# Two-layer graph attention on eight cores: groups of key tiles in batches of three, and a different share of the masking

**Trace summary.** The page is one execution under the profiler, slowest core; times in us unless marked ns, Lnnn a source line. Parts: engine busy times, 40 slices in busy tenths (PEclk is TensorE's granted clock), DMA queues, the critical chain, the costliest instruction groups (busy, mean ns, idle before and its releaser), DMA issues.

```text
span 526.5 us, 18946 instructions; the slowest of 8 cores (523.5 to 526.5 us)
## 1 busy us (share of the span) xinstructions
PE 475.3 (90%) x7705; PEld 379.4 (72%) x7705; DVE 478.9 (91%) x604; ACT 416.1 (79%) x541; POOL 42.4 (8%) x48
## 2 busy tenths in 40 slices
PE   6799889999999989667899998999989998999991
PEld 5799889999999989666536665566656665656661
DVE  2685999999999997999889999999999999999995
ACT  4775879999999989999659787887878787756650
POOL 2000000000000000000110021120311103020110
PEclk9999999999999999899999999999999999999996
DMA  7979653010000054133540036140472206000002
GB/s 204 327 223 272 212 169 103 4 22 23 3 22 3 12 172 126 58 83 83 164 159 2 2 82 197 47 161 3 102 220 72 91 9 154 2 1 4 1 2 80
DMA packets 9236, 48.41 MB, mean 92 GB/s; under 512 B 1336, under 2 KB 1336, under 8 KB 6208
## 3 DMA queue, kind: packets, MB, share of 16 engines
q1 hardware_dynamic: 9152, 47.21, 30.0%
HBM read 37.75 MB, written 1.06 MB: 74 GB/s over the span
## 4 chain that ended last, share of the span: by engine, by line
PE 53%; DVE 22%; issue 10%; ACT 6%; DMA 6%; DVEq 1%; POOL 1%; SPq 0%; POOLq 0%; ACTq 0%
PE bank L628 10%; PE bank L654 9%; PE bank L741 8%; DVE mask_space L1343 6%; PE bank L767 6%; PE bank L745 5%; DMA mask_space<-in_xT 5%; PE bank L726 5%; PE bank L780 4%; PE bank L661 3%; DVE x_lo_space L1243 2%; ACT mask_space L925 2%; DVE mask_space L1336 2%; DVE mask_space L1166 1%; DVE mask_space L1159 1%
## 5 line engine op out<-in xcount | busy, mean ns | idle before, releaser
L1006 ACT ACTIVATE mask_space<-bank,shift 128x1024 f32<-128x1024 f32 x128 | 135.7, 1112 | 52.9 <-PE bank L745 48.8
L1343 DVE TENSOR_TENSOR mask_space<-mask_space 128x1024 f16<-128x1024 f32 x128 | 157.7, 1280 | 6.7 <-DVE mask_space L1336 3.8
L925 ACT ACTIVATE mask_space<-src_space,dst_up 128x512 fp8e4<-128x512 f32 x224 | 141.3, 717 | 0.0
L661 PE MATMUL bank<-mask_space 128*128 128x65 f16 x1408 | 119.3, 195 | 6.2 <-DVE mask_space L1166 2.5
L654 PE MATMUL bank<-mask_space 128*128 128x130 f16 x1344 | 109.4, 221 | 11.5 <-DVE mask_space L1166 7.0
L767 PE MATMUL bank<-x_hi_space,mask_space 128*128 128x129 f16 x768 | 93.6, 220 | 9.0 <-DVE mask_space L1343 8.9
L780 PE MATMUL bank<-x_hi_space,mask_space 128*128 128x65 f16 x1024 | 99.1, 192 | 0.0
L628 PE MATMUL bank<-w_space,x_hi_space 128*128 128x128 f16 (+1 forms) x1024 | 91.4, 221 | 3.7 <-DVE x_lo_space L1116 1.4
L654 PEld LDWEIGHTS bank<-mask_space 128*128 128x128 fp8e4 x1344 | 85.3, 98 | 13.0 <-issue 12.9
L780 PEld LDWEIGHTS bank<-x_hi_space,mask_space 128*128 128x128 f16 x1024 | 88.4, 98 | 7.2
L661 PEld LDWEIGHTS bank<-mask_space 128*128 128x128 fp8e4 x1408 | 86.4, 98 | 7.0 <-issue 7.0
(11 more groups left out here) (149 smaller groups left out, 664.1 us busy)
## 6 DMA issues: line engine op xcount, KB each, us to landing
mask_space<-in_xT SPq DMA_DIRECT2D x8, 1024.0 KB, 9.7
hp_space<-in_x2T SPq DMA_DIRECT2D x4, 2048.0 KB, 11.6
hp_space<-in_v SPq DMA_DIRECT2D x3, 2048.0 KB, 10.1
adj_space<-in_adjT SPq DMA_DIRECT2D x5, 1024.0 KB, 6.5
x_lo_space<-x_lo_space SPq DMA_DIRECT2D x16, 256.0 KB, 4.0
mask_space<-x_lo_space SPq DMA_DIRECT2D x16, 256.0 KB, 4.4
X<-in_adjT SPq DMA_DIRECT2D x3, 1024.0 KB, 7.6
src_space<-src_scratch SPq DMA_DIRECT2D x8, 256.0 KB, 4.5
```

The lines of the kernel that those rows point to most:

```text
L661: last = nc.tensor.matmul(to[:, at : at + F1], rows, both[:, o, :], start=(first and o == 0), stop=(m == UNITS - 1), skip_group_check=True,)
L925: last = act.activation(steps[:, n % STEPS, t * IB : (t + 1) * IB], src_bc[:, h % 2, :], ACT.Relu, bias=dst_up[:, jt, h : h + 1], scale=ST ...
L1006: act.activation(E[:, G % RING, :], psS[G % SCORES], ACT.Exp, bias=shift[:, h : h + 1], scale=SCALE).then_inc(e_ready, 1)
L1343: nc.vector.tensor_tensor(plo[:, G % RING, :], E[:, G % RING, :], Ehi[:, G % RING, :], ALU.subtract).then_inc(plo_done, 1)
```

**Old kernel.**

- time, median of 3: 529.54 us
- the profiled execution's own time: 528.03 us
- its span, slowest core: 526.5 us
- TensorE (PE) busy: 475.3 us, 90%
- VectorE (DVE) busy: 478.9 us, 91%
- ScalarE (ACT) busy: 416.1 us, 79%
- chain that ended last: PE 53%, DVE 22%, issue 10%, ACT 6%, DMA 6%
- granted TensorE clock, slowest core: 0.989

**Task.**

```
def _L1_gnn_ref(x1, x2, v, adj):          # 4096 x 512, 8 heads of 64
    scores = jnp.einsum('hnd,hmd->hnm', q, k)          # q from x1, scaled
    scores = jnp.where(adj > 0, scores, NEG_FILL)
    attn = jax.nn.softmax(scores, axis=-1)
    out = jnp.einsum('hnm,hmd->hnd', attn, vv)

x = _layernorm(x + _L0_gnn_ref(x, adj, L0_gnn_W, L0_gnn_a))   # graph attention, then ELU
x = _layernorm(x + _L1_gnn_ref(x, L1_gnn_x2, L1_gnn_v, adj))
```

**Change tried.**

- TensorE's batches hold 3, 3, 3, 3, 2 and 2 of a head's 16 groups, in place of eight times 2. ScalarE takes its exponents and its side work by the same batches.
- In the first three pairs of heads TensorE masks groups 5 and 13 too (14 of 16; group 5 not in the first head). For these, two more tiles of non-edges are made once by VectorE, in `tiles_alone`. In the last pair the share is what it was (10 of 16, and 12 of 16 near the end).
- The squares, splits and norms of keys, the splits of values and the high and low parts of the queries stand at other groups of the pair. The copy of a head's output by ScalarE stands after group 1's batch in place of group 3's. The fourth low part of the values of a head pair moves into the next pair, at s = 4, and the third to s = 1.

```
         def mask_on_pe(G):
-            return G % 4 in (0, 2) or G % 4 == 3 and not ((H - 2) * GROUPS <= G < AG - 8 and G % 8 == 3)
+            last_pair = G >= (H - 2) * GROUPS
+            if G % 4 == 1:
+                return G % GROUPS in ALONE and G > ALONE[0] and not last_pair
+            return not (last_pair and G < AG - 8 and G % 8 == 3)
...
-        KEY_NORMS_AT = (6, 8, 11, 13)
-        KEY_LOW_AT, VALUE_LOW_AT = (16, 19, 20, 22), (26, 28, 31)
+        ALONE = (5, 13)
+        STARTS = (0, 3, 6, 9, 12, 14, GROUPS)
+        BATCHES = [range(h * GROUPS + a, h * GROUPS + b) for h in range(H) for a, b in zip(STARTS, STARTS[1:])]
+        KEY_SQUARE_AT, KEY_NORMS_AT = (4, 6, 9, 12), (6, 8, 11, 15)
+        KEY_HIGH_AT, KEY_LOW_AT = (15, 17, 19, 22), (17, 20, 23, 26)
+        VALUE_HIGH_AT, VALUE_LOW_AT = (25, 28, 30), (29, 31)
...
# TensorE
+                    if G == ALONE[1]:
+                        pe.wait_ge(alone_made, 2)
...
-                for G in range(0, AG + 2, 2):
-                    if G + 2 < AG:
-                        scores(G + 2)
-                    if G:
-                        weigh(G - 2)
-                        weigh(G - 1)
-                    for J in (G, G + 1):
+                for b, batch in enumerate(BATCHES):
+                    if b + 1 < len(BATCHES):
+                        scores(BATCHES[b + 1])
+                    for G in batch:
+                        weigh(G)
+                    for J in batch:
...
-                            if s == 18:
+                            if s == 20:
                                 turn_norms(1) if c == 1 else turn_key_norms(c)
-                            if s == 22:
+                            if s == 23:
                                 turn_norms_back(1) if c == 1 else turn_key_norms_back(c)
...
# ScalarE
-                for G in range(0, AG, 2):
-                    exponent(G)
-                    exponent(G + 1)
-                    for J in (G, G + 1):
+                for batch in BATCHES:
+                    for G in batch:
+                        exponent(G)
+                    for J in batch:
...
-                        if J > GROUPS and J % GROUPS == 3:
+                        if J > GROUPS and J % GROUPS == 1:
                             outputs(J // GROUPS - 1)
...
-                            if s == 22:
+                            if s == 10:
                                 query_high(c)
...
# VectorE
+                def tiles_alone(i):
+                    nc.vector.tensor_tensor(
+                        words(mT_alone[i]), words(edges(ALONE[i])),
+                        words(every[:, 0:IB]).unsqueeze(1).to_broadcast([P, 2, IB // 4]), ALU.bitwise_xor,
+                    ).then_inc(alone_made, 1)
...
+                    if G in (6, 8):
+                        tiles_alone(G // 2 - 3)
...
-                    if c > 1 and s == 2:
-                        value_low(c - 1, 3)
+                    if c > 1 and s in (1, 4):
+                        value_low(c - 1, 2 + s // 4)
...
-                        if s == 16:
+                        if s == 18:
                             key_max(c)
...
-                        if s == 24:
+                        if s == 13:
                             query_low(c)
-                        if s == 20:
+                        if s == 22:
                             norms_over_rows(1) if c == 1 else key_norms_over_rows(c)
```

More of the change, by code:

```diff
@@ L191, in gat_then_attention @@
         mT = view(adj_space, 0, F8, 2, GROUPS // 4, 3, IB)
+        mT_alone = (view(src_space, SUB * 2 * 3 * F * 2, F8, 2, IB), view(adj_space, 2 * UT * IB * 4 - 2 * IB, F8, 2, IB))
         squares = view(adj_space, 3 * GROUPS // 2 * IB, BF16, SUB, D - P)
@@ L330, in gat_then_attention @@
         mT_last = sem("mT_last")
+        alone_made = sem("alone_made")
         norm_chain = sem("norm_chain")
@@ L420, in no_edges @@
         def no_edges(g):
-            return mT[:, :, g // 4, (0, 0, 1, 2)[g % 4], :]
+            return mT_alone[ALONE.index(g)] if g in ALONE else mT[:, :, g // 4, (0, 0, 1, 2)[g % 4], :]
         def unit_edges(m):
@@ L746, in low_scores, with scores @@
                     last.then_inc(s_ready, 1)
-                def scores(G):
-                    for J in (G, G + 1):
-                        high_scores(J)
-                    for J in (G, G + 1):
-                        low_scores(J)
+                def scores(batch):
+                    for G in batch:
+                        high_scores(G)
+                    for G in batch:
+                        low_scores(G)
                 def weigh(G):
@@ L854, in _ @@
                 keep_busy(6)
-                for G in range(2):
+                for G in BATCHES[0]:
                     high_scores(G)
                     low_scores(G)
-                for G in range(0, AG + 2, 2):
-                    if G + 2 < AG:
-                        scores(G + 2)
-                    if G:
-                        weigh(G - 2)
-                        weigh(G - 1)
-                    for J in (G, G + 1):
+                for b, batch in enumerate(BATCHES):
+                    if b + 1 < len(BATCHES):
+                        scores(BATCHES[b + 1])
+                    for G in batch:
+                        weigh(G)
+                    for J in batch:
                         c, s = J // (2 * GROUPS) + 1, J % (2 * GROUPS)
-                        if s == 0 and J < AG:
+                        if s == 0:
                             turn_queries(2 * c - 1)
@@ L1089, in _ @@
                         if c < PAIRS:
[L1090 to L1095, removed]
-                            if s == 22:
+                            if s in KEY_SQUARE_AT:
+                                key_square(c, KEY_SQUARE_AT.index(s))
+                            if s in KEY_HIGH_AT:
+                                key_high(c, KEY_HIGH_AT.index(s))
+                            if s in VALUE_HIGH_AT:
+                                value_high(c, VALUE_HIGH_AT.index(s))
+                            if s == 10:
                                 query_high(c)
```

**After the run.** The edit cost 1.3% of the run time.

The changed kernel is slower, by less than 2%: 1.0127 times the kernel before, 95% interval 1.009 to 1.0165, which is about 536 us beside 529.5 us.

A forecast was written before the change was run, and what follows sets the result against it. TensorE and VectorE were both taken as hardly resting, with TensorE's own work above VectorE's after the change. Savings of 5.1 + 1.5 - 0.5 = 6.1 us gave 523.5 us, range 518.5 to 529.0.

The forecast's parts named there:

- The larger batches let VectorE lag longer before weighing waits for it: In the second layer's pairs, larger batches give VectorE more slack, so most of TensorE's stall should go; pairs of about 60 us.
- the other 3.2 us per pair: In a 61.7 us pair of heads, time beyond TensorE's own 58.5 us, taken as TensorE waiting for VectorE.
- The masks: Eleven maskings move: nearly 13 us off VectorE, 22 mask products of 0.22 us, 4.8 us, onto TensorE.
- 1.7 each: Forecast saving in us for each of the first three pairs of heads, masks and batches together.
- forecast gain of 6.1 us: Whole kernel: 5.1 us from three pairs plus 1.5 from the last, less 0.5 for extra tiles and longer start.
- The gain of fewer switches: On TensorE, 16 of 64 batches go, each dropping a switch of about 0.1 plus 0.1 us; about 3.4 us back.
- The key work is spread: VectorE's key work, spread out, was counted with larger batches as helping remove most of the stall; no size of its own.
- The last pair: Last pair of heads, where only the batches change: about 1.5 us less.
- The way named to no gain: ScalarE's key work behind three exponents holds TensorE 0.3 us in each of 48 batches; with added products, 535 us.

**Why the prediction was wrong.**

**The main cause.** The change did not only make the batches larger, it also let TensorE weigh each batch right behind the scores of the next one, where it had weighed it one batch later. The scores are then 3.6 groups ahead of the weighing in the mean (the lead) and not 4.5; a group is two tiles of 128 keys. With this order in the kernel before, batches of two and only the copy of a head's output moved with it, the kernel took 556.15 us against 527.8 us, and TensorE's waits for VectorE grew from 8.2 to 27.8 us. With batches of three in this order it took 541.6 us and the waits were 18.9 us. With the masks and the key, value and query work moved, and batches and order left as they were, it took 529.25 us, where the whole change takes about 536. In the second layer, on cores whose granted clock was 1.00 through it, moving the masks took 4.5 us off (243.4 to 238.9), the new places of the key, value and query work gave that back (243.1), and the order with its batches added 7.0 (250.1): this is the loss.

**"The larger batches let VectorE lag longer before weighing waits for it": the step that failed.** The prediction looked at the size of the batches and not at the order, which the same lines of the diff change. The old loop weighs a batch only after the scores of the next two. The larger batch gave VectorE less time: in a batch of three the lead is now 5, 4 and 3 groups, in the last batches of a head 4 to 2; before it was always 5 or 4. So the stall was not removed: TensorE waited 8.6 us for VectorE after and 8.2 before, although VectorE had 14 us less to do. The stall was also taken too large: "the other 3.2 us per pair" was a remainder, and in the pair from 319.9 to 381.6 us TensorE was idle 2.15 us before the change (window, length, PE busy, and the other engines):

```profile
319.90:381.60 61.70, 59.55 (x804) 38.27 (x802) 59.71 (x58) 49.32 (x51) 10.88 (x7) 1.00 0.34 104
```

The Trainium skill, Perfetto Trace Analysis, section Optimization Strategy, says that a gap which repeats on the engine that should be saturated can mean too few buffers. The gaps repeat here, at group 11 of the second head of each of the first three pairs (327.13, 390.09 and 453.02 us, 1.41 us each). But the three score buffers and the six exponent buffers were the same before and after; it was the order of use that changed. Whether more buffers would have closed the gaps, no run shows.

**The masks: right.** Eleven maskings were to move from VectorE to TensorE. TensorE was to get 4.8 us more and VectorE 13 us less, and TensorE was to win because its waits go. With the masks moved and nothing else, each batch weighed one batch later as before, the kernel took 523.79 us, 0.85% or 4.5 us less than before, 22 more mask products included. Its waits for VectorE fell from 8.2 to 1.5 us. The first three pairs got 2.4, 1.0 and 1.2 us shorter, where 1.7 each was forecast for masks and batches together. Most of the forecast gain of 6.1 us was thus there to be had from this part alone.

**The gain of fewer switches, 3.4 us forecast (16 batches at 0.2 us are 3.2): no run shows it by itself.** The busy time of TensorE in the second layer was 234.2 us before and 234.2 us with batches of three and the new order alone, though 16 batches were gone. With the masks moved it was 237.0 us in batches of two and the old order, and 236.7 us in the whole change. The score products did get shorter, 127.6 us in all in the whole change against 131.7 with the masks alone, but such products overlap, and the engine's busy time fell by 0.3 us only. A wait may add to the busy time around it: with the new order alone, same products and as many batches, TensorE was busy 3.6 us longer and had 38 waits in place of 19. Against the gain stand waits for exponents, which grew from 0.3 to 1.5 us: a batch of three needs all three score buffers, so its scores wait for the exponents of the batch before.

**"The key work is spread", counted as a help: wrong.** It was only asked whether VectorE's load would be more even, not what waits for its result. The last low part of the keys moved from group 22 to 26 of a pair, and the transfers that stack the keys for the next pair start after it. The chain that ended last, after the change, shows this at the end of the first pair (start us, us, what; SPq issues the transfers):

```profile
324.63 1.23 DVE x_lo_space L1253
325.93 0.46 SPq L523
326.43 0.58 SPq L523
327.05 0.68 SPq L523
327.78 4.71 DMA mask_space<-x_lo_space
332.73 0.82 PE bank L735 x6
```

The last key part ends at 325.9 us, its last transfer lands at 332.5, and only then can TensorE make the next pair's first scores. Before, that part ran from 315.87 us, and no wait for keys showed:

```profile
315.87 1.75 DVE x_lo_space L1243
```

The wait for keys was 2.7 us after the change. With batches of two weighed one batch later as before and the masks moved, it was 6.2 us, and the new places of the key, value and query work turned a ratio of 0.9915 to the kernel before into 1.0035. In the new order these places are not a loss (1.0169 without them, 1.0127 with them, intervals that overlap): without them TensorE waited 10.8 us for VectorE, with them 8.6 us for VectorE and 2.7 us for keys. Why the waits change places like this was not tested.

**The last pair, forecast 1.5 us shorter, was 3.4 us longer** (55.7 to 59.1 us), though no mask moved there. Groups 1, 3, 5, 9, 11 and 13 of its first head are masked by VectorE, and the batches 3, 4, 5 and 9, 10, 11 have two of them each. In that head TensorE waited 0.72, 1.16 and 1.63 us before the last group of three batches (groups 2, 5 and 11). The same pair took 58.3 us with batches and order alone, so 2.6 of the 3.4 us are theirs.

**The way named to no gain** was ScalarE holding TensorE for 0.3 us in each of 48 batches, with 535 us. The time came out near there by luck: waits for exponents were 1.5 us in all, not 14.

What stays open: whether batches of three, weighed one batch later as in the old loop, would gain. That would have up to nine groups between scores and weighing, as many as the three score buffers and the six exponent buffers hold together, and was not tried. Nor was it measured which of the moved places costs or helps, besides the last key part that the waits show.

**What to carry to other kernels.**

In a loop that runs over several engines, write down for each consumer how many steps the producer is ahead, before and after a change; a rewrite of the loop that looks like tidying can cost a stage of the pipeline. Here, with the same work for every engine, 2.5 groups of lead took 5.3% longer than 4.5 (556.15 against 527.8 us), and 3.6 groups, in batches of three, 2.4% longer (541.6 us). And when work is moved to even out an engine's load, follow its result to the one who waits for it: the last piece of a chain that ends in a transfer has to stay early, however busy its engine is there.

**What the runs showed of the hardware.**

VectorE's low parts took longer while GpSimd worked. The timeline of VectorE after, around 475 us, and of GpSimd in the same stretch:

```profile
475.38 5.58 DVE L1353 TENSOR_TENSOR mask_space<-mask_space 128x1024 f16<-128x1024 f32 x4
```

```profile
475.53 1.55 POOL L451 TENSOR_TENSOR gat<-gat,rd 128x256 f32<-128x256 f32 x1 [7.34 <-DVE rd L1523]
477.31 1.44 POOL L454 TENSOR_TENSOR X<-X,gat 128x256 f32<-128x256 f32 x1 [0.23 <-POOL gat L451]
```

Four low parts took 5.58 us here. In the kernel before, four in a row at 296.79 us, where GpSimd had no work, took 4.63 us:

```profile
296.79 4.63 DVE L1343 TENSOR_TENSOR mask_space<-mask_space 128x1024 f16<-128x1024 f32 x4 [0.17 <-DVE mask_space L1336]
```

The same holds all through the layer before the change: the four sets of four beside GpSimd's pair of instructions took 5.58 or 5.59 us (345.00, 406.79, 470.19, 498.14), and the five others 4.63 (282.89, 351.89, 413.68, 484.41, 505.02). The Trainium skill, SBUF — State Buffer, section Who interferes with whom, says that a VectorE instruction with two SBUF inputs contends with a GpSimd instruction that reads SBUF; the low part has two such inputs, and the 0.95 us agree with that. In the last pair before and after have this alike, 5.58 us for four at 470.19 and at 475.38 us, so it does not explain why that pair got longer.
